# Dyadic-weight attention and feed-forward starts: triangular weights on ScalarE, first gate and up products behind the last values or sums

## The edit

The block weights of the first attention (large and small tiles) are made by ScalarE as an Identity activation with per-partition scale and bias, behind the exponentials of the same head, and no longer by VectorE. The transposes of the feed-forward's weights and of its first group of tokens, and their copies, are issued between items 4 to 13 of the second preparation, through bank 6. The first gate and up products of the first feed-forward come directly behind the last value products. In the second feed-forward the transposes of the first tokens stand behind those of the last sums, the first gate and up products come ahead of the output products, and the sums and statistics of the last two groups come behind the first rounding. The Silu table is loaded behind the last exponential, and in the second feed-forward the later token groups are rounded one pair later. GpSimd finishes the rounding of the first early token group within the iteration of its own tile instead of the next.

```diff
--- before.py
+++ after.py
@@ -202,6 +202,8 @@
 
         NPREP = len(prep_items(0))
         LG_BANK = [4, 5, 0, 1]
+
+        FFN_AT = {NPREP + 4: "gate", NPREP + 7: "up", NPREP + 10: "down", NPREP + 13: "tokens"}
         GATE_SUMS_AT, GATE_ROWS_AT = 3, 4
 
         def prep_on_act(n):
@@ -292,7 +294,7 @@
             jobs += [("x", 0), ("x", 1)]
             for p in range(NT // 2):
                 jobs.append(("h", p))
-                if p % 2 == 0 and p // 2 + 2 < NG:
+                if p % 2 == f and p // 2 + 2 < NG:
                     jobs.append(("x", p // 2 + 2))
             return jobs
 
@@ -464,6 +466,7 @@
         D_AT = {e: n for n, e in enumerate(e for e in PLAN if e[0] in ("s1", "os", "bo"))}
         S2_AT = {e: n for n, e in enumerate(e for e in PLAN if e[0] == "s2")}
         LAST_S1 = [e for e in PLAN if e[0] == "s1"][-1]
+        LAST_S2 = [e for e in PLAN if e[0] == "s2"][-1]
 
 
         def d_bank(n):
@@ -760,9 +763,36 @@
                 pe.wait_ge(g_ready, 1)
                 nc.tensor.transpose(bank(6, P), GT[:], ident).then_inc(gr_psum, 1)
 
+            def ffn_weights(what):
+
+                if what == "gate":
+                    pe.wait_ge(q_done, 2)
+                    pe.wait_ge(x_ready[1], NI - 1)
+                elif what == "tokens":
+                    pe.wait_ge(ffw_ready, 3)
+                    pe.wait_ge(q_done, q_index(0, "x", 0) + 1)
+                else:
+                    pe.wait_ge(ffw_ready, 1 if what == "up" else 2)
+                if what == "tokens":
+                    for t in range(GROUP):
+                        last = nc.tensor.transpose(bank(6)[:, P * t:P * t + P], XN[:, t, :], ident)
+                    last.then_inc(xt_psum[1], 1)
+                    return
+                for c in range(3):
+                    n = FCH[c]
+                    if what == "down":
+                        last = nc.tensor.transpose(PS[0:n, 6 * BANK + P * c:6 * BANK + P * c + P],
+                                                   FWD[:, P * c:P * c + n], ident)
+                    else:
+                        last = nc.tensor.transpose(bank(6)[:, P * c:P * c + n],
+                                                   FWR[0:n, 3 * (what == "up") + c, :], ident[0:n, 0:n])
+                last.then_inc(ffw_psum, 1)
+
             def prep(b):
                 for r, (kind, k) in enumerate(prep_items(b)):
                     n = b * NPREP + r
+                    if n in FFN_AT:
+                        ffn_weights(FFN_AT[n])
                     if n == GATE_SUMS_AT:
                         gate_sums()
                     if n == GATE_ROWS_AT:
@@ -878,6 +908,8 @@
                 for T in range(b * NI, b * NI + SMALL):
                     if T >= 2:
                         pe.wait_ge(x_ready[1], T - 1)
+                    if T == NI:
+                        pe.wait_ge(xt_ready[1], 1)
                     mm(bank(6 + T % 2, D), XNT[:, P * T:P * T + P], ident, start=True, stop=False, skip_group_check=True)
                     for h in range(H):
                         small_transposes(T, h)
@@ -917,24 +949,25 @@
                     pe.wait_ge(qk_raw, T - NI - 3)
                 mm(bank(qk_bank(T), 2 * D), XNT[:, P * T:P * T + P], BWQ, start=True, stop=True).then_inc(qk_psum, 1)
 
+            def first_tokens():
+
+                pe.wait_ge(q_done, q_index(1, "x", 0) + 1)
+                for t in range(GROUP):
+                    last = nc.tensor.transpose(bank(4)[:, P * t:P * t + P], XE[:, t, :], ident)
+                last.then_inc(xt_psum[3], 1)
+
+            def output_products():
+                for n in range(NG // NB):
+                    pe.wait_ge(ao_ready, n + 1)
+                    for t in range(GROUP):
+                        last = mm(bank(6 + n)[:, P * t:P * t + P], AOT[:, n, P * t:P * t + P], BWO,
+                                  start=True, stop=True)
+                    last.then_inc(bo_psum, 1)
+
             def ffn(f):
                 if stop <= 2 * f + 1:
                     return
                 k_ln = 1 + 2 * f
-                def weight_transposes():
-
-                    pe.wait_ge(q_done, 2)
-                    for c in range(6):
-                        o = (c // 3) * BANK + (c % 3) * P
-                        n = FCH[c % 3]
-                        nc.tensor.transpose(PS[:, o:o + n], FWR[0:n, c, :], ident[0:n, 0:n])
-                    for c in range(3):
-                        n = FCH[c]
-                        last = nc.tensor.transpose(PS[0:n, 2 * BANK + P * c:2 * BANK + P * c + P],
-                                                   FWD[:, P * c:P * c + n], ident)
-                    last.then_inc(ffw_psum, 1)
-                    pe.wait_ge(ffw_ready, 3)
-
                 def butterfly_columns():
 
                     pe.wait_ge(bf_con_load, 48)
@@ -958,6 +991,8 @@
 
                     if n >= 1:
                         pe.wait_ge(h_ready, n)
+                    else:
+                        pe.wait_ge(weighted, 2 + NT * H)
                     for t in range(2):
                         T = 2 * p + t
                         for c in range(2):
@@ -981,6 +1016,8 @@
 
                 def down(p):
                     n = f * (NT // 2) + p
+                    if p < 2:
+                        pe.wait_ge(x_ready[k_ln], NT)
                     if p >= 2:
                         pe.wait_ge(x_ready[k_ln + 1], 2 * (p - 1))
                     for t in range(2):
@@ -991,12 +1028,11 @@
                                       start=(c == 0), stop=(c == 2))
                     last.then_inc(fo_psum, 1)
 
-                x_transposes(0)
-                if f == 0:
-                    weight_transposes()
                 for p in range(NT // 2 + 2):
                     if p < NT // 2:
                         gate_up(p)
+                    if f == 1 and p == 0:
+                        output_products()
                     if f == 0 and p == 0 and stop >= 6:
                         butterfly_columns()
                     if f == 0 and p == 2 and stop >= 6:
@@ -1120,17 +1156,12 @@
                                                        OS[:, c, P * i:P * i + P], ident)
                         last.then_inc(d_full, 1)
 
+                first_tokens()
                 pe.wait_ge(d_left, len(D_AT))
                 for n, g in enumerate(range(NG // NB, NG)):
                     for t in range(GROUP):
-                        last = nc.tensor.transpose(bank(n)[:, P * t:P * t + P], AO[:, GROUP * g + t, :], ident)
+                        last = nc.tensor.transpose(bank((5, 7)[n])[:, P * t:P * t + P], AO[:, GROUP * g + t, :], ident)
                     last.then_inc(ao_psum, 1)
-                for n in range(NG // NB):
-                    pe.wait_ge(ao_ready, n + 1)
-                    for t in range(GROUP):
-                        last = mm(bank(6 + n)[:, P * t:P * t + P], AOT[:, n, P * t:P * t + P], BWO,
-                                  start=True, stop=True)
-                    last.then_inc(bo_psum, 1)
 
             rotary_attention()
             ffn(1)
@@ -1415,6 +1446,10 @@
                                          bias=GT[:, bass.ds(h + T * H, 1)], scale=-1.0)
                 nc.scalar.activation(E[:, k, P * i:P * i + P], CL[:, k, :], ACT.Exp,
                                      scale=-1.0).then_inc(decay_ready, 1)
+                for c in range((i >= 2) + (i >= 4)):
+                    nc.scalar.activation(WT[:, k, P * c:P * c + P], tril, ACT.Identity,
+                                         bias=SP[:, T, bass.ds(h * LV + (8 + c), 1)],
+                                         scale=DLT[:, T, c, bass.ds(h, 1)]).then_inc(wt_ready, 1)
 
             def evac(T, it, k):
 
@@ -1440,6 +1475,9 @@
                                          bias=GT[:, h + T * H:h + T * H + 1], scale=-1.0)
                 diag = e[:, P * i:P * i + P]
                 nc.scalar.activation(diag, diag, ACT.Exp, scale=-1.0).then_inc(decay_ready, 1)
+                if i >= 2:
+                    nc.scalar.activation(small_wt(h), tril, ACT.Identity, bias=SP[:, T, h * LV + 8:h * LV + 9],
+                                         scale=DLT[:, T, 0, h:h + 1]).then_inc(wt_ready, 1)
 
             def small_evac(T, h):
                 n, bk = T * H + h, h % 2
@@ -1449,9 +1487,24 @@
                 w = P * (T % NI + 1)
                 nc.scalar.copy(quarter(AT, h)[:, 0:w], bank(4 + bk, w)).then_inc(tr_ev[bk], 1)
 
+            def ffn_weights(what):
+                if what == "tokens":
+                    evac_xt(1, 0, 6)
+                    return
+                act.wait_ge(ffw_psum, 1 + ("gate", "up", "down").index(what))
+                if what == "gate":
+                    nc.scalar.copy(WGUT[:, 0:FF], bank(6, FF)).then_inc(ffw_ready, 1)
+                elif what == "up":
+                    nc.scalar.copy(WGUT[:, FF:2 * FF], bank(6, FF)).then_inc(ffw_ready, 1)
+                else:
```

(51 more changed lines are left out.)

## What the kernel has to compute

```python
def attn_a(x):                       # 8 heads, 128 numbers each, 12 levels
    G = cumsum(-softplus(x @ Wg.T + bg))
    lam = softplus((x @ Wdl.T).reshape(b, t, H, LV) + Lparam)
    # lvl[t, s]: 0 for s == t, l for t - s in [2**(l-1), 2**l)
    lamw[b, h, t, s] = lam[b, t, h, lvl[t, s]]
    A = scores * exp(G[t] - G[s]) * lamw          # for s <= t
    out = (A @ v) @ Wo.T + x
    return layer_norm(out) * ln_g + ln_b

def ffn(x):                          # blocks of 16 rounded to an FP4 grid
    gate = q(x) @ q(w_gate).T        # 128 -> 352
    y = q(x) @ q(w_up).T
    return q(silu(gate) * y) @ q(w_down).T

def attn_b(x):                       # 16 heads of 8 numbers, rotary, full softmax
    ...
    return out @ Wout + bout
```

## Where the time went without the edit

| what | value |
|---|---|
| time, median of 3 | 1161.85 us (1160.81 to 1164.8) |
| profiled execution: its own time, its span | 1163.23 us, 1161.4 us |
| busy: TensorE, VectorE, ScalarE, GpSimd | 1003.8, 902.2, 647.3, 525.6 us |
| mean granted TensorE clock | 0.94 |
| block weights on VectorE, large tiles (L1865) | 128 operations, 52.5 us |
| block weights on VectorE, small tiles (L1908) | 32 operations, 14.5 us |
| Exp of a 128x128 block on ScalarE (L1416) | 299 ns |
| four transposes of 128x128 (L952) | 0.60 us |
| statistics of one group of four tiles (L1737, L1740) | 0.87 us and 0.38 us |

### One profiled run, no edit

The page is one execution under the profiler, slowest core; times in us unless marked ns, Lnnn a source line. Parts: engine busy times, 40 slices in busy tenths (PEclk is TensorE's granted clock), DMA queues, the critical chain, the costliest instruction groups (busy, mean ns, idle before and its releaser), DMA issues. The chain is left out here.

```text
span 1161.4 us, 18909 instructions
## 1 busy us (share of the span) xinstructions
PE 1003.8 (86%) x6123; PEld 588.9 (51%) x6123; DVE 902.2 (78%) x2246; ACT 647.3 (56%) x1083; POOL 525.6 (45%) x818
## 2 busy tenths in 40 slices
PE   6989999996899995577999999999999766688878
PEld 4467887845678874454222222232222234566656
DVE  5676986536899763999999999999999579587561
ACT  3654555333455543144488888878888722354343
POOL 1255654204665431464566737874532335403331
PEclk9989999998999998797599999999999978699979
DMA  6743232504332202000000001111110000000001
GB/s 186 243 148 120 82 100 67 187 1 146 111 108 73 73 0 69 0 1 1 1 1 1 1 19 38 55 37 56 44 49 1 4 22 1 0 1 2 1 1 37
DMA packets 50408, 60.56 MB, mean 52 GB/s; under 512 B 2154, under 2 KB 46098, under 8 KB 49812
## 3 DMA queue, kind: packets, MB, share of 16 engines
q1 hardware_dynamic: 50324, 59.51, 15.9%
HBM read 40.56 MB, written 18.94 MB: 51 GB/s over the span
## 5 line engine op out<-in xcount | busy, mean ns | idle before, releaser
L2118 DVE TENSOR_REDUCE BIG<-PS 128x1 f32<-128x512 f32 x512 | 319.1, 683 | 22.8 <-PE PS L1075 21.2
L1569 ACT ACTIVATE MID<-PS 128x1024 f32<-128x1024 f32 x193 | 192.0, 1025 | 36.1 <-PE PS L1085 34.4
L1075 PE MATMUL PS<-MID 64*128 64x512 bf16 x512 | 164.5, 402 | 7.9 <-DVE BIG L2118 3.7
L1085 PE MATMUL PS<-MID 64*128 64x512 bf16 x512 | 125.6, 386 | 2.8 <-ACT MID L1569 2.1
L1075 PEld LDWEIGHTS PS<-MID 64*128 64x128 bf16 x512 | 38.2, 94 | 171.8 <-DVE BIG L2118 148.4
L1099 PE MATMUL PS<-MID,BIG 128*32 128x512 f32 x772 | 113.9, 606 | 0.2
L825 PEld LDWEIGHTS PS<-BIG,MID 128*128 128x128 f32 x832 | 97.3, 192 | 6.4 <-issue 3.8
L796 PE MATMUL PS<-BIG,XNT 128*128 (+4 forms) x256 | 100.0, 513 | 0.0
L2351 POOL TENSOR_TENSOR MID<-MID 128x256 f32<-128x256 f32 x64 | 48.9, 765 | 110.3 <-ACT MID L1416 106.0
L1430 ACT COPY MID<-PS 128x512 f32<-128x512 f32 (+3 forms) x128 | 58.4, 508 | 72.4 <-PE PS L815 72.3
L825 PE MATMUL PS<-BIG,MID 128*128 (+1 forms) x832 | 98.1, 275 | 0.0
(11 more groups left out here) (326 smaller groups left out, 2242.6 us busy)
## 6 DMA issues: line engine op xcount, KB each, us to landing
skew<-MID SPq DMA_DIRECT2D x16, 1024.0 KB, 4.7
MID<-skew SPq DMA_DIRECT2D x16, 1024.0 KB, 5.6
BIG<-sums SPq DMA_DIRECT2D x2, 2048.0 KB, 11.7
MT<-in_L_ffn_up_weights SPq DMA_DIRECT2D x5, 512.0 KB, 3.8
NW<-in_L_ffn_down_weights SPq DMA_DIRECT2D x5, 512.0 KB, 3.6
BIG<-sums SPq DMA_DIRECT2D x4, 512.0 KB, 4.5
BIG<-sums SPq DMA_DIRECT2D x2, 1024.0 KB, 7.2
NW<-in_L_ffn_up_weights SPq DMA_DIRECT2D x4, 512.0 KB, 3.7
```

Of the source, the lines that this page charges most:

```text
L1075: mm(d_bank(D_AT[e]), Q1T[u % 2][rows, h // 2, P * i:P * i + P], KT[u % 2][rows, h // 2, BANK * c:BANK * c + BANK], start=True, stop=True) ...
L1085: last = mm(slot[:, BANK * k:BANK * k + BANK], KT[u % 2][rows, r, P * j:P * j + P], Q2T[rows, r, BANK * c:BANK * c + BANK], start=True, st ...
L1569: nc.scalar.activation(PSLOT[n % NP], slot, ACT.Exp).then_inc(a_left, 1)
L2118: nc.vector.reduce_max(MX[:, u % 2, i, h, c:c + 1], d_bank(n), AX.X).then_inc(d_left, 1)
```

## Forecast, written ahead of the run

It took TensorE as the limit in the first attention's large tiles, VectorE as the nearer one in the small tiles and the limit in the feed-forwards, which begin late; 4 + 9 - 2 + 4 = 15 us, so 1147 us, range 1139 to 1155.

## Measured

The edit saved 1.3% of the run time.

The changed kernel takes 1146.58 us (median of 4, 1145.4 to 1147.45) against 1161.33 us (1160.45 to 1164.8) of the kernel before on the same chip: ratio 0.9874, 95% interval 0.9853 to 0.9895. Beside another set of runs of the kernel before, on another chip, it took 1150.68 us against 1162.11 us: ratio 0.9895, interval 0.9869 to 0.9921. It is 11 to 15 us faster.

The account below looks back on a forecast made before the run.

Parts of the forecast that it names:

- The first start: First feed-forward start: with weights and tokens transposed beforehand VectorE starts near 448.6 instead of 457.87, so 9 us go.
- The transposes in the second preparation: Second preparation, where TensorE is full: the 13 transposes moved there cost 2 us back.
- The weights: First attention: 67.0 us leave VectorE for ScalarE; only the small tiles' 32 operations (14.5 us) count, 4 us gained.
- The slower case: Large tiles: Identity activations delay copies TensorE's value products need; 128 heads losing 0.3 us, 38 us, 1185 us; slower 0.05.
- The second start: Second feed-forward: VectorE starts 7.6 us earlier, 3.8 us back for sums and statistics between quantisations, net 4 us.

## Review

### Why the prediction was right, and where its terms were off

The forecast was 1147 us and the time 1146.58 us. The size came out, partly by luck: one term was nearly all lost, and larger gains elsewhere and a stretch without any edit made up for it.

**Main cause.** At the start of the first feed-forward ScalarE stood at a layer norm whose statistics came last, and what was written behind it started behind it. In the kernel before it sat idle for 7.36 us there; the copies of the first tokens and of the weights, whose transposes had ended by 444.87 us, started at 451.08, behind the layer norm, and VectorE's first product came 14.37 us behind the last value product; in the changed kernel it comes 3.85 us behind it, 10.5 us earlier. With only this start put back as it was, the changed kernel took 1157.33 us against 1160.09 of the kernel before, so 9 to 11 us of the gain went. With only that layer norm moved behind the first Silu, in the otherwise untouched kernel before, the start fell to 6.17 us and the kernel took 1151.53 us against 1160.09, 0.83% less (interval 0.58 to 1.08%), where the whole change has 1.26% and 1.05% in two comparisons: this one moved layer norm has most of the gain.

**The first start, 9 us forecast, 10.5 us measured: right in kind, too small.** The forecast took the 5.10 us that lay between the start of the first gate and up products and VectorE's first product, and set them behind the last values. Those products took 4.20 us at a granted clock of 0.62, on a TensorE that had been busy for 1.28 of the 9.1 us before them. Directly behind the value products they take 2.53 us at a granted clock of 1.00. That is 1.67 us that the sum left out; of it 1.25 us arrived (3.85 us instead of 5.10), because VectorE, whose product could start when the Silu ended at 445.17 us, was busy with its own statistics until 445.94. The forecast that the stage behind moves as a whole held: the next stretch took 461.38 us where it had taken 462.17.

**The transposes in the second preparation, 2 us forecast as a cost, 1.4 us measured.** TensorE is busy through the whole preparation, for 27.63 us without them and 29.07 us with them, and the difference is the same in every trace. The value products of the first attention, 180 us later, ended 1.5 to 3.3 us later with them (442.01 to 443.05 us in four traces, against 439.76 and 440.54 us in two with the weights on ScalarE), but traces with the same code differ there by 1.0 us. What the transposes bring at the start is 2.3 us (6.17 against 3.84 us). Transposing beforehand therefore brought 0.9 us at the most; the order on ScalarE was the gain.

**The weights, 4 us forecast, 3 us measured at their own stage.** 67 us of work taken off VectorE moved the end of the first attention by 2.96 us (443.50 to 440.54, where traces with the same code differ by up to 1.0 us), and the kernel by 0.12%, interval 0.30% faster to 0.05% slower. In the large tiles TensorE is busy 30.00 of 30 us before and after, while VectorE fell from 26.93 to 19.72: that taking work off VectorE there returns almost nothing, the forecast had right. That VectorE is the nearer limit among the small tiles, with 29.64 of 30 us, it read from a window (310 to 340 us) in which four operations belong to small tiles and twelve to large ones. From 275 to 300 us, among the small tiles, VectorE was busy 20.04 of 25 us and TensorE 19.76, so neither was full. Of the 2.96 us, 2.3 were all the same gained outside the large tiles. The forecast took each new activation for 0.3 us, after the Exp of the same block with 299 ns; the Identity with a per-partition scale and bias took 482 ns. The trace of the kernel before had the nearer case, the layer norm's activation of the same shape and with two per-partition operands, 480 ns at the median. The slower case that the forecast named, TensorE waiting for each new activation, counted 128 heads in the large tiles at 0.3 us, 38 us. There are 64 heads with two activations each, so the estimate is 62 us (128 times 0.482). It did not come about: between 100 and 230 us ScalarE still sat idle for TensorE ahead of its copies, 25.6 us in all, where it had been 37.5 us.

The Trainium skill, "ScalarE: Activation LUTs", section "What ACT_TABLE_LOAD costs", puts an activation with immediate scale and bias at 186 ns plus 0.833 ns per element, and about 93 ns more for each operand that is a per-partition pointer. By that an estimate for 128 elements is 293 ns with none and 479 ns with two. The traces agree, 299 and 482 ns.

**The second start, net 4 us forecast, 0.2 us measured: the step that failed.** The forecast moved VectorE's first product 7.6 us earlier and gave 3.8 us back for the sums and statistics that now fall between roundings on VectorE. The product did come earlier, by 9.2 us relative to the end of the rotary attention (15.87 to 6.66 us). But the forecast counted only VectorE's own work and put ScalarE's wait at nothing. Those statistics now came behind the first rounding, and ScalarE stood in its order at the two layer norms that need them, 10.99 us idle, ahead of the second Silu; VectorE sat idle 5.90 us for that Silu. From the end of the rotary attention to the last sum of the second feed-forward it is 87.11 us before and 86.91 us after. With the two layer norms moved behind the second Silu that stretch is 81.73 us, 5.2 us shorter, and the kernel took 1142.8 us, where the changed kernel took 1150.68 beside it (about 3.5 us of that difference lie in the last stretch, which this edit does not touch). The 9.0 us that the changed kernel gave back behind its first product are thus 5.2 us of this wait and 3.8 us of VectorE's own work, as forecast. It is the same cause as at the first start: what the change removed there, it built again here.

**What made up for the failed term.** 16.4 us lie between the two profiled spans; 13.0 us of them come ahead of the last sum of the second feed-forward. The other 3.4 us lie where the code is the same. A second execution of the changed kernel, on another chip, did not have them (154.33 us in the last stretch against 150.85, and 154.25 in the kernel before), and the changed kernel there was at a ratio of 0.9895 and not 0.9874. That trace has 10.7 us ahead of the last sum. So the forecast of 14.9 us was met by a gain of 11 to 13 us and by a stretch that varies with the execution, and that part is luck.

What makes the last stretch vary is open. In 40 us of it the granted clock was 0.91 in the shorter execution of the changed kernel and 0.83 in the longer; but with only the weights moved, the clock there was 0.79 and the stretch was 149.42 us.

Open: the stretch between the first feed-forward and the end of the rotary attention is 461.4 to 464.4 us over eight traces, whatever was edited, and the times of one kernel spread by up to 8.4 us; that was not followed up. With the second start put back alone the changed kernel took 1152.58 us (1146.46 to 1154.89) against 1160.09, more than its stretches account for, so the worth of that part has only been read from its stretch, 0.2 to 1.2 us.

### What to carry to other kernels

When a stage starts late, look first at what stands ahead of the needed instruction in its own engine's order: a call that waits for the newest data, placed ahead of copies whose data is old, costs its whole wait, and moving it behind them cost nothing here. When work is postponed, follow every engine that will now stop for it, not only the engine that does it. And take the gain from the stretches of two traces, not from the difference of two spans, where stretches with the same code differ by microseconds: here the last one by up to 5 us.

### What the runs showed of the hardware

- The same eight gate and up products (128x352, f32) took 2.53 us at a granted clock of 1.00 directly behind other matmuls, and 4.20 and 4.02 us at 0.62 and 0.65 when they came after a pause (ahead of the first of these, TensorE was busy for 1.28 of 9.1 us). In this kernel closing the gap ahead of TensorE shortened the products too.
- On ScalarE an Identity of 128x128 f32 with per-partition scale and bias takes 482 ns, an Exp of the same block with an immediate scale 299 ns. On VectorE the same weights took 450 ns on average, with 330 ns at the least, so the move to ScalarE does not make the operation itself cheaper.
- The same last stretch of the kernel, with no edit in it, ran in 149.3 to 150.9 us in five traces and in 154.3 or 154.2 us in three. The one kernel that was profiled twice had 150.85 us with a granted clock of 0.91 in a part of it, and 154.33 us with 0.83. That clock alone does not order the traces: two with 0.79 in the same part had 149.25 and 149.42 us.
